# Macaron block: the Q, K and V phase with parts cut out of PSUM, biases as product rows and V computed chunk by chunk

## What was changed

Cutting into parts: the fp32 value stays in its PSUM bank. ScalarE (first tile) and VectorE (second tile) copy it out rounded to bf16; TensorE subtracts that part in the bank by a product with the negative identity; this is done twice, and the third copy is the third part. GpSimd has no part in it. The biases of Q and K and the embedding are products of a matrix of ones with three bf16 rows each, added in the same PSUM group; the rows are made once at the start. The squares and the scaling of Q read PSUM. The products for V run in every chunk, and the bias of V and the bias added to x wait until the ring has begun. PSUM banks are laid out anew, the last normalised x lies in another region, the ring takes the keys chunk by chunk (outermost), so that it begins before the last chunk of K has been loaded, and stores and loads of leading and other parts are separate. The semaphores of the phase are cleared in each block.

```diff
 SHIFT = 2
 LOW = HPG // 2
 VE = HD + 1
-E_BANK, O_BANK, M_BANK = 0, 4, 5
+O_BANK, M_BANK, E_BANK = 0, 1, 4
+XV_BANK, Q_BANK, K_BANK, QT_BANK = 0, 2, 4, 6
 M_BANKS = 3
 LN_SET, LN_EXP_SET = 5, 6
-Q_SLOT = (1, 2, 0)
-K_SLOT = (0, 1, 2)
+K_SLOT, Q_SLOT = (0, 1, 2), (1, 2, 0)
+TRIPLE = 3
...
     def tile_of(tile):
         p, low = divmod(tile, 2)
-        h, r = divmod(p, TPC * C)
-        qt, kc = divmod(r, C)
+        kc, r = divmod(p, TPC * LOW)
+        h, qt = divmod(r, TPC)
         return h + (0 if low else LOW), qt, kc
...
+                def load_k_lead(c):
+                    sp.wait_ge(lead_stored["k"][0], LEAD_OUT * (c + 1))
+                    load_rows(k6, k_lead, LEADING, 0, 0, c * CH, (c + 1) * CH, first_in if c < C - 1 else k_last_in)
+                def load_k_rest(c):
+                    sp.wait_ge(rest_stored["k"][0], REST_OUT * (c + 1))
+                    load_rows(k6, k_rest, REST, 0, 1, c * CH, (c + 1) * CH, rest_in)
+                def load_q_lead(c0, c1, loaded):
+                    sp.wait_ge(lead_stored["q"][0], LEAD_OUT * c1)
+                    load_rows(q6, q_lead, LEADING, 0, 0, c0 * CH, c1 * CH, loaded)
...
                     if c >= 1:
-                        store_q(c - 1)
-                        load_k0(c - 1)
+                        store_k_rest(c - 1)
+                        load_k_lead(c - 1)
+                        store_q_lead(c - 1)
+                        load_k_rest(c - 1)
+                        store_q_rest(c - 1)
+                    if c == 1:
+                        load_q_lead(0, 1, first_in)
+                        load_q_rest(0, 1, rest_in)
+                    store_k_lead(c)
+                store_k_rest(C - 1)
+                load_k_lead(C - 1)
+                store_q_lead(C - 1)
+                store_q_rest(C - 1)
+                load_k_rest(C - 1)
+                load_q_lead(1, C, q_more_in)
+                load_q_rest(1, C, q_more_in)
+                for x in "kq":
                     for kt in range(KIN):
-                        if (c, kt) == (C - 1, KIN - 1):
-                            sp.wait_ge(k_late, s + 1)
-                        else:
-                            sp.wait_ge(k_parts, s * (KIN * C - 1) + KIN * c + kt + 1)
-                        rows, at = slice(kt * P, (kt + 1) * P), slice(c * CH, (c + 1) * CH)
-                        for half in range(2):
-                            sp.dma_start(k_lead[rows, 2 * half:2 * half + 2, at], kst[:, kt, 0:2, :])\
-                              .then_inc(k_stored[kt], 16)
-                        sp.dma_start(k_rest[rows, :, at], kst[:, kt, 0:3:2, :]).then_inc(k_stored[kt], 16)
-                    if c == 1:
-                        load_q0(0, 1, q0_loaded)
-                load_k0(C - 1)
-                store_q(C - 1)
-                load_q0(1, C, q0_rest)
+                        sp.wait_ge(lead_stored[x][kt], LEAD_OUT * C)
+                        sp.wait_ge(rest_stored[x][kt], REST_OUT * C)
                 load_operands(1)
...
+            gp.memset(ones[:, :], 1.0).then_inc(pool_setup, 1)
             gp.wait_ge(setup_done, 1)
             def ffn(b, s, layer):
-                for c in range(C):
-                    for a in range(KIN - (c == C - 1)):
-                        gp.wait_ge(k_read, s * KIN * C + KIN * c + a + 1)
-                        pool.did(gp.tensor_tensor(kf[:, a, :], kf[:, a, :], kst[:, a, 0, :], ALU.subtract))
-                        pool.wait(gp, b)
-                        waited(gp)
-                        pool.did(gp.tensor_copy(kst[:, a, 1, :], kf[:, a, :]))
-                        pool.wait(gp, b)
-                        gp.tensor_tensor(kst[:, a, 2, :], kf[:, a, :], kst[:, a, 1, :], ALU.subtract)\
-                          .then_inc(k_parts, 1)
-                gp.wait_ge(xt_ps, (s + 1) * KIN * C)
+                gp.wait_ge(xn_ready, (s + 1) * C)
                 waited(gp)
                 gp.memset(v_all[:, :, :, HD:VE], 1.0).then_inc(v_ones, 1)
+                gp.wait_ge(max_ready, NT // 4)
                 for c in range(C):
-                    gp.wait_ge(v_copied, s * (KT // 2) + (c + 1) * (TPC // 2))
+                    gp.wait_ge(v_copied, 2 * (c + 1))
                     rows = v_all[:, c * TPC:(c + 1) * TPC, :, 0:HD]
                     bias = bv[:, :].rearrange("p (h d) -> p h d", h=H).unsqueeze(1).broadcast_to([P, TPC, H, HD])
                     gp.tensor_tensor(rows, rows, bias, ALU.add).then_inc(v_ready, 1)
                 if layer == 0:
                     for c in range(C):
                         gp.wait_ge(x_again[c], (b + 1) * 16)
-                gp.wait_ge(v_ready, (s + 1) * C)
+                gp.wait_ge(v_ready, C)
                 waited(gp)
                 gp.tensor_tensor(x_res[:, :, :], x_res[:, :, :],
                                  bp[:, :].unsqueeze(1).broadcast_to([P, KT, D]), ALU.add).then_inc(bp_added, 1)
...
             def ffn(b, s, layer):
-                def parts(c, bank, kind_ps, n0, f, stage, first, stored, bias, done):
-                    for a in range(KIN):
-                        act.wait_ge(kind_ps, n0 + a + 1)
+                def part(x, c, i):
+                    bank, stage, slot = (K_BANK, kst, K_SLOT[i]) if x == "k" else (QT_BANK, qst, Q_SLOT[i])
+                    if i == 0:
+                        act.wait_ge(k_ps if x == "k" else qt_ps, 2 * c + 1)
                         if c >= 1:
-                            act.wait_ge(stored[a], (s * C + c) * STORED)
-                        act.activation(f[:, a, :], ps[:, bank + a, :], ACT.Identity,
-                                       bias=bias[:, a:a + 1] if bias is not None else 0.0)
-                        act.activation(stage[:, a, first, :], ps[:, bank + a, :], ACT.Identity,
-                                       bias=bias[:, a:a + 1] if bias is not None else 0.0).then_inc(done, 1)
-                transposed(s * C, xt_ps, xt_sb, xn_t, 0)
+                            act.wait_ge(lead_stored[x][0], LEAD_OUT * c)
+                            act.wait_ge(rest_stored[x][0], REST_OUT * c)
+                    else:
+                        act.wait_ge(left[x][i - 1], 2 * c + 1)
+                    act.activation(stage[:, 0, slot, :], ps[:, bank, :], ACT.Identity).then_inc(part_act[x][i], 1)
+                def xt_copy(c):
+                    for kt in range(KIN):
+                        act.wait_ge(xt_ps, 2 * c + kt + 1)
+                        act.copy(xn_t[:, kt, c * CH:(c + 1) * CH], ps[:, XV_BANK + kt, :]).then_inc(xt_sb, 1)
+                xt_copy(0)
                 for c in range(C):
-                    n0 = s * KIN * C + KIN * c
+                    if c >= 1:
+                        part("q", c - 1, 0)
+                        part("k", c - 1, 2)
                     for a in range(2):
-                        act.wait_ge(q_added, s * 2 * C + 2 * c + a + 1)
-                        act.activation(qsq[:, a, :], qn[:, a, :], ACT.Square).then_inc(q_sq, 1)
+                        act.wait_ge(q_ps, 2 * c + a + 1)
+                        if c >= 1:
+                            act.wait_ge(q_ss, c)
+                        act.activation(qsq[:, a, :], ps[:, Q_BANK + a, :], ACT.Square).then_inc(q_sq, 1)
+                    if c >= 1:
+                        part("q", c - 1, 1)
+                    act.wait_ge(q_ss, c + 1)
+                    guess(b, rnorm[:, 1, :], rnorm[:, 0, :]).then_inc(q_rn, 1)
+                    if c == 0:
+                        act.wait_ge(xn_ready, (s + 1) * C)
+                    for i in range(2):
+                        act.wait_ge(v_ps, 2 * c + i + 1)
+                        act.copy(v_all[:, c * TPC + 2 * i:c * TPC + 2 * i + 2, :, 0:HD],
+                                 ps[:, XV_BANK + i, :].rearrange("p (t h d) -> p t h d", t=2, h=H)).then_inc(v_copied, 1)
+                    part("k", c, 0)
+                    if c >= 1:
+                        part("q", c - 1, 2)
                     if c + 1 < C:
-                        transposed(s * C + c + 1, xt_ps, xt_sb, xn_t, c + 1)
-                    act.wait_ge(q_ss, s * C + c + 1)
-                    guess(b, rnorm[:, 1, :], rnorm[:, 0, :]).then_inc(q_rn, 1)
-                    parts(c, 4, k_ps, n0, kf, kst, K_SLOT[0], k_stored, bk, k_read)
-                    if c == C - 1:
-                        for i in range(KT // 2):
-                            act.wait_ge(v_ps, s * (KT // 2) + i + 1)
-                            act.copy(v_all[:, 2 * i:2 * i + 2, :, 0:HD],
-                                     ps[:, E_BANK + i % 4, :].rearrange("p (t h d) -> p t h d", t=2, h=H))\
-                               .then_inc(v_copied, 1)
-                    parts(c, 6, qt_ps, n0, qf, qst, Q_SLOT[0], q_stored, None, qt_read)
+                        xt_copy(c + 1)
+                    part("k", c, 1)
+                part("q", C - 1, 0)
+                part("k", C - 1, 2)
+                part("q", C - 1, 1)
```

(228 more changed lines are left out.)

80 lines of the change are left out of this document (38 added, 42 removed).

## The computation

```python
def _L0_ffn_ref(x, Wq, bq, Wk, bk, Wv, bv, Wp, bp, Wr, br, Ws, bs, temperature, query_embedding):
    def heads(W, b):
        y = x @ W.T + b
        return y.reshape(Bsz, Nn, H, hd).transpose(0, 2, 1, 3)
    q, k, v = heads(Wq, bq), heads(Wk, bk), heads(Wv, bv)
    q_norm = q / jnp.linalg.norm(q, axis=-1, keepdims=True)
    q_scaled = (q_norm + query_embedding[None]) * jax.nn.softplus(temperature)[None]
    attn = jnp.einsum('bhqd,bhkd->bhqk', q_scaled, k) / math.sqrt(hd)
    attn = jax.nn.softmax(attn, axis=-1)
    h = jnp.einsum('bhqk,bhkd->bhqd', attn, v)
    ...   # gates by softmax and the 3 largest, then the projection Wp

x = x + 0.5 * _L0_ffn_ref(_layernorm(x), ...)
x = x + _L0_attn_ref(_layernorm(x), ...)
x = x + 0.5 * _L0_ffn_ref(_layernorm(x), ...)
```

## Baseline

| what | value |
|---|---|
| median of 3 runs | 7458.67 us (7457.58 to 7459.49) |
| the profiled execution's own time | 7458.94 us |
| span in its trace | 7457.1 us |
| TensorE busy (matmul) | 6932.6 us, 93% |
| VectorE busy | 6473.1 us, 87% |
| ScalarE busy | 4727.9 us, 63% |
| GpSimd busy | 415.1 us, 6% |
| chain that ended last | VectorE 78% (67% the row maxima), TensorE 14%, issue 4%, ScalarE 3% |

### One profiled run, no edit

The page is one execution under the profiler, slowest core; times in us unless marked ns, Lnnn a source line. Parts: engine busy times, 40 slices in busy tenths (PEclk is TensorE's granted clock), DMA queues, the critical chain, the costliest instruction groups (busy, mean ns, idle before and its releaser), DMA issues.

```text
span 7457.1 us, 120843 instructions
## 1 busy us (share of the span) xinstructions
PE 6932.6 (93%) x46976; PEld 2420.1 (32%) x46976; DVE 6473.1 (87%) x11991; ACT 4727.9 (63%) x5823; POOL 415.1 (6%) x256
## 2 busy tenths in 40 slices
PE   6999889999799988999979998899998999889998
PEld 3222352222322246222332224622233222452222
DVE  8999659997899965999789995599978999559996
ACT  2777534777377753577737775357773777535776
POOL 3000011000200001000020000200002000020000
PEclk7999998999799999899979999989997999998999
DMA  5000011000400001100040000210004000021000
GB/s 152 18 18 1 1 51 52 18 18 13 125 18 18 1 1 64 39 18 18 12 125 18 18 1 1 70 33 18 18 15 123 18 18 1 1 79 24 18 18 24
DMA packets 182801, 242.72 MB, mean 33 GB/s; under 512 B 15168, under 2 KB 160448, under 8 KB 182208
## 3 DMA queue, kind: packets, MB, share of 16 engines
q1 hardware_dynamic: 182208, 234.78, 11.4%
HBM read 124.62 MB, written 109.05 MB: 31 GB/s over the span
## 4 chain that ended last, share of the span: by engine, by line
DVE 78%; PE 14%; issue 4%; ACT 3%; DMA 1%; SPq 0%; DVEq 0%; PEldq 0%; ACTq 0%
DVE pmax L807 67%; PE ps L1064 3%; PE ps L1296 3%; ACT work L526 2%; PE ps L1130 2%; PE ps L1161 1%; DVE st_words L761 1%; PE ps L1235 1%; PE ps L1150 1%; PE ps L1057 1%; PE ps L1089 1%; DVE work L731 1%; DVE x_res L870 1%; DVE st_words L945 1%; PE ps L1115 1%
## 5 line engine op out<-in xcount | busy, mean ns | idle before, releaser
L807 DVE TENSOR_REDUCE pmax<-ps 128x1 f32<-128x512 f32 x8192 | 5083.6, 683 | 66.3 <-PE ps L1150 22.4
L526 ACT ACTIVATE work<-ps 128x1024 f32<-128x1024 f32 x4096 | 3995.3, 1021 | 1624.9 <-PE ps L1130 1612.8
L1130 PE MATMUL ps<-work,k 64*128 64x512 bf16 (+1 forms) x16384 | 3198.1, 380 | 5.8
L1150 PE MATMUL ps<-k,work 64*128 64x512 bf16 x8192 | 2994.8, 401 | 153.4 <-DVE pmax L807 80.8
L1161 PE MATMUL ps<-work 128*32 128x512 f32 x16384 | 2181.9, 605 | 4.8 <-ACT work L526 4.8
L1130 PEld LDWEIGHTS ps<-work,k 64*128 64x128 bf16 (+1 forms) x16384 | 964.3, 94 | 2093.8 <-ACT work L526 1583.1
L1150 PEld LDWEIGHTS ps<-k,work 64*128 64x128 bf16 x8192 | 768.7, 94 | 1557.0 <-DVE pmax L807 1257.3
L1161 PEld LDWEIGHTS ps<-work 128*32 128x32 f32 x16384 | 322.4, 108 | 509.7 <-issue 496.9
L825 DVE RECIPROCAL rden<-ps 128x16 f32<-128x16 f32 x128 | 32.3, 253 | 420.8 <-PE ps L1216 419.7
L424 POOL TENSOR_TENSOR ksb<-ksb,work 128x512 f32<-128x512 f32 x56 | 68.3, 1220 | 3083.4 <-ACT work L495 3083.4
L457 POOL TENSOR_SCALAR work<-work 128x512 f32<-128x512 f32 x32 | 65.5, 2047 | 3010.6 <-ACT work L628 3010.0
(11 more groups left out here) (140 smaller groups left out, 3971.5 us busy)
## 6 DMA issues: line engine op xcount, KB each, us to landing
k_lead<-work SPq DMA_DIRECT2D x128, 256.0 KB, 2.5
q_lead<-work SPq DMA_DIRECT2D x128, 256.0 KB, 2.5
k<-k_lead SPq DMA_DIRECT2D x48, 512.0 KB, 6.8
work<-q_lead SPq DMA_DIRECT2D x48, 512.0 KB, 11.6
k_rest<-work SPq DMA_DIRECT2D x64, 256.0 KB, 2.9
q_rest<-work SPq DMA_DIRECT2D x64, 256.0 KB, 2.8
k<-k_rest SPq DMA_DIRECT2D x48, 256.0 KB, 8.1
work<-q_rest SPq DMA_DIRECT2D x48, 256.0 KB, 12.7
```

Of the source, the lines that this page charges most:

```text
L526: act.activation(prob[:, g % 2, 2 * half:2 * half + 2, :], ps[:, E_BANK + 2 * half:E_BANK + 2 * half + 2, :], ACT.Exp)\
L807: ve.tensor_reduce(pmax[:, at:at + 1], ps[:, bank, :], AX.X, ALU.max).then_inc(max_free, 1)
L1130: return pe.matmul(ps[:, E_BANK + 2 * (h % LOW) + h // LOW, :], k6[rows, at_k:at_k + P], q6[rows, at_q:at_q + CH], start=not rest, stop=bo ...
L1150: pe.matmul(ps[:, bank, :], q6[lead_rows(h), at_q:at_q + P], k6[lead_rows(h), at_k:at_k + CH], start=True, stop=True).then_inc(max_ready, 1)
```

## On the chip

The kernel now needs 0.55% less time.

| | before | after |
|---|---|---|
| median | 7458.67 us | 7418.9 us (5 runs) |
| ratio, 95% interval | | 0.9945 [0.9931, 0.9959] |
| span in the trace | 7457.1 us | 7411.6 us |

The account below looks back on a forecast made before the run. TensorE was to bound the rebuilt Q, K and V phase: eight phases fall from 657 to 572 us, 85 us go, bias rows cost some 8 once, giving 7382 us from 7458.7, range 7350 to 7425.

Parts of the forecast that it names:

- the phases as forecast: Eight Q, K and V phases: from 657 us to 572, about 71.5 us each, so 85 us go.
- TensorE would bound the rebuilt phase: Q, K and V phase: with Q ready behind V and K, TensorE needs 15.9 us a chunk, about 71.5 a phase.
- The estimate of 0.22 us for a bf16 product of 512 columns: Phase, TensorE: half of an fp32 record's 0.45 us; products worth 14 of these add 3.1 us a chunk.
- the fp32 terms: Phase, TensorE, per chunk: Q 3.6 us, V 13.98 / 4 = 3.5, K 3.6, two sets of transposes 2.1.
- slow products at a phase's start: Start of each phase: first products take 6.70 instead of 3.6 us, adding 3 us.
- The tail from the last turned Q to the first maximum: End of each phase: adds 4 to 5 us to the four chunks' 64 us.
- the hand-overs between product and copy would be hidden: Phase: hidden behind other products; if bare, four a chunk at 1.1 us add 17.6 us a phase, 7523 us; slower: 0.04.
- What the old phase lost its time to: Old phase: TensorE waits 5 us every later chunk for VectorE's normalised Q; GpSimd slows VectorE (a cast took 8.91 us).
- Nothing is given back behind the phase: Ring's first 85 elements and main loop: they stay bound by VectorE, so no time is given back there.
- The ring's 85 elements up to the first exponential: Start of the ring, behind the phase: stays bound by VectorE, nothing given back.
- The setup: Kernel start: making the bias rows costs some 8 us once.

## Afterwards

### Why the prediction held in direction and range, and missed in size

The forecast was 7382 us (7350 to 7425), a gain of 77 us; measured were 7418.9 us and 40 us. The main cause of the measured outcome: the eight Q, K and V phases lost 109.2 us in the trace, as TensorE hardly waits in them any more (idle 22.0 of 78.7 us in the first phase before, 4.1 of 68.6 after), and 63.6 us were given back: 42.5 because TensorE clears 40 more semaphores between the main loop and the transpositions behind it, 11.9 between the first maximum and the first exponential, and 9.2 at the start.

**That the measured time lies in the range is in part luck.** Two errors cancelled: the phases gave 109.2 us where 85 were forecast, 24 more, and 54.4 us were lost in the two stretches where nothing was. With the phases as forecast and these two losses the sum is 7382 + 42.5 + 11.9 = 7436 us, outside the range.

**That TensorE would bound the rebuilt phase was right.** It was to need 15.9 us a chunk and 71.5 us a phase; measured were 15.45 and 68.4. The estimate of 0.22 us for a bf16 product of 512 columns was right (the trace spaces them 0.21 to 0.22 us apart); the fp32 terms were taken from durations that overlap (16 products of 256 columns are listed at 3.62 us, but what follows them starts after 3.45). For slow products at a phase's start 3 us were added; the first chunk took 0.9 us more than the middle ones (mean of the eight). The tail from the last turned Q to the first maximum, forecast at 4 to 5 us, was 6.0 (mean; 5.4 to 6.8). TensorE's granted clock in the phase was 0.97 against 0.82 to 0.88 in three phases before, with its long idle times gone. With the bias products left out the spacing of the chunks fell by 1.28 us, just their own time, and the kernel to 7381.65 us.

**That the hand-overs between product and copy would be hidden was right** in the body of a phase. Bare they show only in the last chunk: TensorE waited 0.88, 3.52 and 0.88 us there in the second block,

```profile
1135.79 0.59 PE L1178 MATMUL ps<-work,neg_ident 128*128 128x512 bf16 x2 [3.52 <-DVE work L774]
```

the longest of them because VectorE had to wait until the store of the earlier Q parts had left their buffer:

```profile
1134.95 1.29 DVE L774 CAST work<-ps 128x512 bf16<-128x512 f32 x2 [3.85 <-DMA q_rest<-work]
```

**What the old phase lost its time to was seen, but not sized.** The prediction named two things: TensorE waiting 5 us in every later chunk for the normalised Q, and GpSimd slowing VectorE. The waits for Q in the second block were 2.17, 6.61 and 5.20 us in the first three chunks and none in the last, where the products for V covered it; behind the last turned Q TensorE then waited 7.68 and 5.96 us, which the prediction did not count. A cast of 512 elements on VectorE lasted 8.91 us there beside GpSimd's add to x of 9.07. With GpSimd's bias of V and its add to x put off until the ring has begun, and nothing else changed, the old kernel took 7393.76 us, its phases 69.0 us less, and the cast 0.43 us. That is 25 us faster than the whole change. In the rebuilt phase the same line is worth nothing that stands out of the noise (7414.46 us without it, 7418.9 with it), since VectorE reads PSUM there: its casts keep their 0.69 us beside GpSimd's add. So 69.0 and 109.2 are not parts of one sum: the line alone takes 69.0 us from the phases, the rebuilding alone 106.0, and both together 109.2. To credit the gain to the rebuilding was right; that most of it was to be had for one line was not seen.

The Trainium skill, page "SBUF — State Buffer", section "Who interferes with whom", has this as a rule: a VectorE instruction in a two-port mode, which a cast within SBUF can enter, and a GpSimd instruction exclude each other for the whole instruction; so do a VectorE instruction with two SBUF inputs and a GpSimd instruction that reads SBUF; a VectorE instruction with at most one SBUF input outside those modes does not contend. The traces told of here agree: held were SBUF casts and two-input passes (8.91 us instead of 0.43, 2.56 instead of 0.69), free were the casts out of PSUM (0.69), the maxima, and a reduction of 64 elements out of SBUF (0.22).

**"Nothing is given back behind the phase" was the step that failed.** The prediction took everything behind the phase as unchanged. TensorE's program now has 50 clears of semaphores where there were 10, between the wait for the last product with V and the first transposition:

```diff
                 pe.wait_ge(max_free, RING)
+                pe.wait_ge(bp_added, s + 1)
                 for done in (qk_ready, exp_done, pv_done, o_copied, max_ready, max_free, m_step, mrow_ready, mrow_in,
-                             ops_loaded):
+                             ops_loaded, first_in, k_last_in, q_more_in, rest_in, xt_ps, xt_sb, q_ps, q_sq, q_ss, q_rn,
+                             q_done, qt_ps, k_ps, v_ps, v_copied, v_ready):
                     pe.sem_clear(done)
+                for x in "kq":
+                    for done in lead_stored[x] + rest_stored[x] + part_act[x] + part_dve[x] + left[x]:
+                        pe.sem_clear(done)
                 pe.sem_inc(attn_done, 1)
```

TensorE is the engine that everything waits for there, so all 40 lie bare: from the last exponential to the first reciprocal 9.0 us a block against 3.7. With the 40 clears given to GpSimd early in the main loop the gap is 3.7 us again and the kernel takes 7373.26 us, 46 less than the changed kernel. That is 0.13 us a clear.

**The ring's 85 elements up to the first exponential, forecast as bound by VectorE, are not bound by its own work alone.** In the blocks of layer 0 GpSimd's add to x meets two tiny SBUF casts, which then last 4.75 us (1.99 before, 0.25 free), and the first exponential waits for their result. With the add put behind it this stretch was 51.9 us in every block, 19.0 less in sum, and the kernel took 7405.73 us, 13.2 less. With both corrections, the clears on GpSimd and the later add, it took 7351.07 us: the two losses add.

**The setup was sized well**: the first product for Q came 9.2 us later, with VectorE making the bias rows before it; 8 were forecast.

What follows for the change as a whole: from the old kernel with its one put-off wait (span 7390.8 us) the rebuilding takes a further 40.1 us from the phases, and pays 42.5 for the clears, 9.2 for the setup and 8.7 before the first exponential. It gains against that kernel only once the clears are off TensorE (7373.26 against 7393.76 us). Which part of the rebuilding (the cutting in PSUM, the bias products, V in every chunk, the order of the ring) takes how much stays open, and so does what the old kernel would take with its add to x put off still further, behind the first exponential.

### What to carry to other kernels

Count what a diff adds to the sequencer of the engine that everything waits for, clears and waits too, and not only the instructions that the profile lists: they appear as "issue" before the next instruction, and an idle engine can do them. Before an engine's passes are rewritten, compare each one's duration within the stretch with its own shortest: a cast of 0.43 us that lasts 8.91 is being held, and moving the other engine's work is one line. What is moved has to land where the other engine has no pass of the kind that is held, or a cast of eight elements pays for it.

### What the runs showed of the hardware that was not expected

A semaphore clear on TensorE cost 0.13 us (42.5 us for 8 x 40), with no line of its own in the profile. GpSimd's add of 4096 elements a partition held even two casts of eight elements until it ended (4.75 us instead of 0.25), and left VectorE's reads of PSUM alone: maxima of 0.60 us each and casts of 0.69 went on beside it. A reduction of 64 elements from SBUF went on beside it too (0.22 us).
